# Attention scores on one NeuronCore: row maxima subtracted by ScalarE for half of the heads, the mask added by GpSimd for a quarter, roots by power on GpSimd, first stacks loaded alone

## What was changed

For odd heads ScalarE now subtracts: it writes maximum minus score, and the exponential takes that with a scale of -1. For heads 3, 7, 11 and 15 GpSimd adds the mask to the bias in F ahead of time, and TensorE's mask matmul is left out. GpSimd makes the inverse roots, by an add and a power; all Newton instructions of VectorE go. For the first sequence the second piece of both stacks is asked for only when the first piece has landed, and VectorE's statistics of sequences 1 and 2 come behind its work on q and k parts instead of ahead of it. In the last step the final norm's roots are made group by group.

```diff
+    POOL_MASKED = (3, 7, 11, 15)
+    AHEAD = 3
-        def newton_seed(dve, mv, nt, stats_sem, seed_sem, v0, s0, n):
...
-        def newton_round(dve, nt, step_sem, k):
...
+        CENTER_ENGINE = ('vec', 'act', 'vec', 'act')
...
             (sync queue)
-                for h0, h1, done in ((0, G, sm["first_in"]), (G, H, k_in[0])) if b == 0 else ((0, H, k_in[b % 2]),):
-                    sp.dma_start(kstack[0:KROWS, b % 2, h0:h1, :]...
+                h1 = G if b == 0 else H
+                sp.dma_start(kstack[0:KROWS, b % 2, 0:h1, :]...
...
+                if b == 0:
+                    sp.wait_ge(sm["first_in"], 16 * (NPARTS + 1))
+                    sp.dma_start(kstack[0:KROWS, 0, G:H, :]...
             (GpSimd)
+            def mask_scores(n, h):
+
+                r = (n * NG + h // G) % RING
+                pool.wait_ge(f_in[r], 16 * ((n * NG + h // G) // RING + 1))
+                pool.wait_ge(sm["maskb_ready"], n + 1)
+                z = F[:, r, h % G, :, :]
+                pool.tensor_tensor(out=z, in0=z, in1=maskb[:, n % 2, :, :], op=ALU.add
+                                   ).then_inc(sm["pool_masked"], 1)
+            def rstd_of(dst, var, done):
+
+                eps_added[0] += 1
+                pool.tensor_scalar(dst, var, EPS, None, ALU.add).then_inc(sm["eps_added"], 1)
+                pool.wait_ge(sm["eps_added"], eps_added[0])
+                pool.tensor_tensor(out=dst, in0=dst, in1=exponent[:, :].to_broadcast(list(dst.shape)),
+                                   op=ALU.pow).then_inc(done, 1)
...
             (ScalarE)
                 for h0, h1, done in ((0, G, sm["first_in"]), (G, H, q_in[0])):
+                    if h0:
+                        act.wait_ge(sm["first_in"], 16 * (NPARTS + 1))
...
-                                     ACT.Exp).then_inc(sm["probs_ready"], 1)
+                                     ACT.Exp, scale=(-1.0 if center_engine(h) == "act" else 1.0)
+                                     ).then_inc(sm["probs_ready"], 1)
+
+            def center(n, h):
+
+                r = (n * NG + h // G) % RING
+                act.wait_ge(sm["scores_read"], H * n + h + 1)
+                for t in range(QT):
+                    z = F[:, r, h % G, t, :]
+                    last = nc.scalar.activation(z, z, ACT.Identity, bias=mx[:, n % 2, t, h:h + 1], scale=-1.0)
+                last.then_inc(sm["act_centered"], 1)
...
+                    c, at = item((H * n + h - 1) // H, 0), (h - 1) % H
+                    if c is not None and center_engine(at) == "act":
+                        center(c, at)
             (VectorE)
-            EARLY = 3 * QT
-            stats1(QT, EARLY)
             for k, w in enumerate((1, 0)):
...
+            stats1(QT, EARLY)
             stats1(EARLY, B * QT)
-            newton_seed(...); newton_steps(...)
...
+                if h in POOL_MASKED:
+                    dve.wait_ge(sm["pool_masked"], len(POOL_MASKED) * n + POOL_MASKED.index(h) + 1)
...
                         scores(c, h)
-                        if h >= 1:
+                        if h >= 1 and center_engine(h - 1) == "vec":
                             center(c, h - 1)
-                        if h == H - 1:
+                        if h == H - 1 and center_engine(h) == "vec":
                             center(c, h)
             (TensorE)
-                mm(bank[:, :], idb[:, :], maskb[:, n % 2, :, :].rearrange("p t s -> p (t s)"),
-                   start=True, stop=False)
+                on_pe = h not in POOL_MASKED
+                if on_pe:
+                    mm(bank[:, :], idb[:, :], maskb[:, n % 2, :, :].rearrange("p t s -> p (t s)"),
+                       start=True, stop=False)
                 for t in range(QT):
                     last = mm(bank[:, t * S:(t + 1) * S], qstack[0:KROWS, n % 2, h, t * P:(t + 1) * P],
-                              kstack[0:KROWS, n % 2, h, :], start=False, stop=(t == QT - 1))
+                              kstack[0:KROWS, n % 2, h, :], start=not on_pe, stop=(not on_pe or t == QT - 1))
```

More of the change, by code:

```diff
@@ L37, in cond_seq_kernel @@
     NPARTS = 3
+    POOL_MASKED = (3, 7, 11, 15)
+    AHEAD = 3
     KROWS = NPARTS * NPARTS * HD
+    EARLY = 3 * QT
     LAG = 4
@@ L44, in cond_seq_kernel @@
     ROUND = 12582912.0
-    ROUNDS = 3
-    MAGIC = float(0x5F3759DF)
     qparts_dram = nc.dram_tensor("qparts_dram", [2, NPARTS, HD, H, S], bf16).ap()
@@ L79, in cond_seq_kernel @@
         st1 = sb("st1", [P, B * QT, 6])
+        exponent = sb("exponent", [P, 1])
         mv1 = sb("mv1", [P, B * QT, 2])
-        nt1 = sb("nt1", [P, 4, B * QT])
+        rstd1 = sb("rstd1", [P, B * QT])
         z1 = sb("z1", [P, 2, QT, D])
@@ L105, in cond_seq_kernel @@
         mv2 = sb("mv2", [P, 2, QT, 2])
-        nt2 = sb("nt2", [P, 4, QT])
+        rstd2 = sb("rstd2", [P, QT])
         z2 = sb("z2", [P, QT, D])
@@ L127, in cond_seq_kernel @@
         mv3 = sb("mv3", [P, B * QT, 2])
-        nt3 = sb("nt3", [P, 4, B * QT])
+        rstd3 = sb("rstd3", [P, B * QT])
         nmr3 = sb("nmr3", [P, B * QT])
@@ L155, in cond_seq_kernel @@
             emb_x emb_sin emb_exp emb_silu ada_mm ada_ready dom_ready wsel_mm wsel_ready
-            stats1 y1_seed nt1_step z1_ready t1_done x1T_ready x1bT_ready qkp_done qk_ready
+            exponent_set eps_added stats1 rstd1_ready z1_ready t1_done x1T_ready x1bT_ready qkp_done qk_ready
             rest_ready part2_ready parts_ready
-            vp_done v_ready maskb_ready scores_done scores_read centered
+            vp_done v_ready maskb_ready scores_done scores_read vec_centered act_centered pool_masked
             nan_ready turned probs_ready ctx_done ctxA_ready tc_done rsum_fixed rsum_inv
-            ctxn_ready tc2_done ctxT_ready o_done x2_ready stats2 y2_seed nt2_step z2_ready
+            ctxn_ready tc2_done ctxT_ready o_done x2_ready stats2 rstd2_ready z2_ready
             t2_done hT_ready ff1_done u_ready th_ready g_ready ff2_done x3_ready dn_done hid_ready
-            ghid_ready eo_done eo_ready up_done st3_step y3_seed nt3_step y_step y_ready
+            ghid_ready eo_done eo_ready up_done st3_step rstd3_ready y_step y_ready
             nmr_ready y_norm last_step last_ready
@@ L188, in using, with center_engine, centered_by @@
             return (s // H, s % H // G) if 0 <= s < B * H and s % G == 0 else None
-        def newton_seed(dve, mv, nt, stats_sem, seed_sem, v0, s0, n):
[L192 to L200, removed]
-        def newton_round(dve, nt, step_sem, k):
[L204 to L222, removed]
+        CENTER_ENGINE = ('vec', 'act', 'vec', 'act')
+        def center_engine(h):
+            return CENTER_ENGINE[h % len(CENTER_ENGINE)]
+        def centered_by(k):
+            period = len(CENTER_ENGINE)
+            by = center_engine(k)
+            each = CENTER_ENGINE.count(by)
+            return sm[by + "_centered"], k // period * each + CENTER_ENGINE[:k % period + 1].count(by)
         @block.sync
@@ L278, in _ @@
                 sp.wait_ge(parts_out[1], 16 * NPARTS * (b + 1))
-                for h0, h1, done in ((0, G, sm["first_in"]), (G, H, k_in[0])) if b == 0 else ((0, H, k_in[b % 2]),):
-                    sp.dma_start(kstack[0:KROWS, b % 2, h0:h1, :].rearrange("p h s -> p (h s)"),
-                                 kparts_dram[b % 2].rearrange("j i d h s -> (j i d) (h s)")[:, h0 * S:h1 * S]
-                                 ).then_inc(done, 16)
+                h1 = G if b == 0 else H
+                sp.dma_start(kstack[0:KROWS, b % 2, 0:h1, :].rearrange("p h s -> p (h s)"),
+                             kparts_dram[b % 2].rearrange("j i d h s -> (j i d) (h s)")[:, 0:h1 * S]
+                             ).then_inc(sm["first_in"] if b == 0 else k_in[b % 2], 16)
                 if b >= 1:
@@ L289, in _ @@
                                      ).then_inc(q_in[b % 2], 16)
+                if b == 0:
+                    sp.wait_ge(sm["first_in"], 16 * (NPARTS + 1))
+                    sp.dma_start(kstack[0:KROWS, 0, G:H, :].rearrange("p h s -> p (h s)"),
+                                 kparts_dram[0].rearrange("j i d h s -> (j i d) (h s)")[:, G * S:H * S]
+                                 ).then_inc(k_in[0], 16)
                 for g in range(2 if b == 0 else 1, NG):
@@ L310, in _ @@
         def _(pool):
+            pool.memset(exponent[:, :], -0.5).then_inc(sm["exponent_set"], 1)
             pool.memset(vaug[:, :, :, :, :], 0.0).then_inc(sm["ones_set"], 1)
@@ L335, in qk_part3, with rstd1_out, rstd2_out, rstd3_out @@
                                    op=ALU.subtract).then_inc(sm["parts_ready"], 1)
+            def mask_scores(n, h):
[5 more added lines that the diff above has]
+                                   ).then_inc(sm["pool_masked"], 1)
+            eps_added = [0]
+            def rstd_of(dst, var, done):
[4 more added lines that the diff above has]
+                                   op=ALU.pow).then_inc(done, 1)
+            def rstd1_out(t0, t1):
```

(81 more changed lines are left out.)

## The computation

```python
def _ln(x):
    return (x - mean(x)) / jnp.sqrt(var(x) + EPS)
scale, shift = split(silu(_sin_emb(timestep)) @ W_ada + b_ada)
x = _ln(src) * (1.0 + scale) + shift
q, k, v = heads(x @ Wq + bq), heads(x @ Wk + bk), heads(x @ Wv + bv)
scores = einsum('bhqd,bhkd->bhqk', q / sqrt(8), k) + attention_bias     # (8, 16, 256, 256)
scores = jnp.where(src_mask, -jnp.inf, scores)
ctx = einsum('bhqk,bhkd->bhqd', softmax(scores), v)
x = x + (ctx @ Wo + bo)
x = x + _gelu2((_ln(x) * g2 + beta2) @ W1 + b1) @ W2 + b2
# adapter: down projection, gelu, the expert of domain_id, domain embedding, up projection
hidden = up(expert(gelu(x @ down_W.T + down_b)))
return _ln(hidden + x) * ln_gamma + ln_beta
```

## Baseline

| | us |
|---|---|
| median of 3 runs | 304.12 (301.9 to 310.0) |
| the profiled execution, time | 302.5 |
| its span | 300.3 |
| VectorE busy | 257.3 (86%) |
| TensorE busy, matmuls | 249.0 (83%) |
| ScalarE busy | 145.7 (49%) |
| GpSimd busy | 28.7 (10%) |
| GpSimd, one float32 add or subtract of 128x512 (L328) | 1.163 |
| share of VectorE in the chain that ended last | 63% |
| first matmul of scores starts at | 30.14 |
| last subtraction of a maximum ends at | 255.79 |

### Its profile

How to read it: one execution, slowest core, us unless ns; L and a number is a source line. 1 busy time by engine, 2 the same in 40 slices (tenths; PEclk the granted TensorE clock), 3 DMA queues, 4 the chain that set the end, 5 groups by cost and what they waited for, 6 DMA issues and landing times.

```text
span 300.3 us, 6069 instructions
## 1 busy us (share of the span) xinstructions
PE 249.0 (83%) x1928; PEld 175.2 (58%) x1928; DVE 257.3 (86%) x1195; ACT 145.7 (49%) x286; POOL 28.7 (10%) x40
## 2 busy tenths in 40 slices
PE   0450977898899989998999899989998999899950
PEld 0340644576567756675767576757665776565720
DVE  4592799499999999999999999999999899574556
ACT  3400445274555555645655465546564536655050
POOL 2000110030011001100110011002000000200032
PEclk9999999799999999999999999999999999999575
DMA  5969978967993897389649945994697000000012
GB/s 141 334 186 226 301 223 199 341 204 206 271 329 117 178 331 221 106 197 337 197 132 229 336 136 141 210 347 137 195 260 231 1 2 0 3 1 0 2 52 87
DMA packets 55603, 53.70 MB, mean 179 GB/s; under 512 B 4546, under 2 KB 53987, under 8 KB 54564
## 3 DMA queue, kind: packets, MB, share of 16 engines
q1 hardware_dynamic: 54956, 52.53, 61.9%
q10 hardware_dynamic: 616, 0.79, 1.0%
HBM read 45.97 MB, written 7.34 MB: 177 GB/s over the span
## 4 chain that ended last, share of the span: by engine, by line
DVE 63%; PE 17%; DMA 10%; issue 6%; SPq 2%; ACT 1%; ACTq 0%; POOL 0%; DVEq 0%
DVE F L662 24%; DVE F L674 18%; DMA qstack<-qparts_dram 5%; PE bank L851 4%; DMA x_sb<-in_x 3%; PE bank L1040 3%; DVE u L754 2%; DVE u L741 2%; DMA qparts_dram<-parts 2%; PE bank L983 2%; PE bank L973 2%; DVE nt L209 1%; PE bank L889 1%; PE bank L920 1%; DVE z L733 1%
## 5 line engine op out<-in xcount | busy, mean ns | idle before, releaser
L438 ACT ACTIVATE PT<-bank 128x512 f32<-128x512 f32 x128 | 75.6, 598 | 79.7 <-PE bank L851 79.7
L662 DVE CUSTOM_DVE_ANT_0 F<-bank,F 128x256 f32<-128x256 f32 x256 | 97.2, 415 | 13.0 <-PE bank L892 13.0
L674 DVE TENSOR_SCALAR F<-F,mx 128x256 f32<-128x256 f32 x256 | 85.4, 377 | 0.0
L851 PE MATMUL bank<-idf,F 128*128 128x128 f32 x512 | 77.5, 274 | 0.3 <-ACT PT L438 0.2
L889 PE MATMUL bank<-maskb,idb 128*128 128x512 bf16 x128 | 50.1, 392 | 20.6 <-DMA qstack<-qparts_dram 10.9
L851 PEld LDWEIGHTS bank<-idf,F 128*128 128x128 f32 x512 | 60.4, 141 | 3.1 <-DVE F L674 0.9
L892 PE MATMUL bank<-kstack,qstack 72*128 72x256 bf16 x256 | 50.3, 278 | 0.0
L892 PEld LDWEIGHTS bank<-kstack,qstack 72*128 72x128 bf16 x256 | 25.6, 100 | 18.3 <-issue 1.4
L920 PE MATMUL bank<-PT,vaug 128*32 128x256 f32 x512 | 34.3, 385 | 0.0
L889 PEld LDWEIGHTS bank<-maskb,idb 128*128 128x128 bf16 x128 | 12.6, 98 | 36.7 <-issue 19.1
L662 DVE DVE_READ_ACCUMULATOR2_ANT mx<- 128x1 f32 x256 | 20.4, 80 | 0.0
(11 more groups left out here) (116 smaller groups left out, 299.6 us busy)
## 6 DMA issues: line engine op xcount, KB each, us to landing
F<-in_fside SPq DMA_DIRECT2D x32, 1024.0 KB, 12.6
kparts_dram<-parts SPq DMA_DIRECT2D x24, 192.0 KB, 2.4
kstack<-kparts_dram SPq DMA_DIRECT2D x7, 576.0 KB
qstack<-qparts_dram SPq DMA_DIRECT2D x21, 192.0 KB
qparts_dram<-parts SPq DMA_DIRECT2D x7, 192.0 KB, 2.8
x_sb<-in_x SPq DMA_DIRECT2D x8, 128.0 KB, 6.1
out<-x_sb SPq DMA_DIRECT2D x3, 256.0 KB, 2.3
mask_sb<-in_mask SPq DMA_DIRECT2D x8, 64.0 KB, 9.8
```

What stands on the lines that cost most here:

```text
L438: nc.scalar.activation(PT[:, k % NPT, :, :], ZB[k % 2][:, :].rearrange("p (t q) -> p t q", t=QT), ACT.Exp).then_inc(sm["probs_ready"], 1)
L662: last = nc.vector.tensor_tensor_reduce(out=F[:, r, h % G, t, :], in0=SB[h % 2][:, t * S:(t + 1) * S], in1=F[:, r, h % G, t, :], scale=1.0 ...
L674: last = nc.vector.tensor_scalar(z, z, mx[:, n % 2, t, h:h + 1], None, ALU.subtract)
L851: return mm(dst, src, idf[:, :], start=start, stop=stop, is_transpose=True)
```

## On the chip

The changed kernel takes 286.49 us (median of 4 runs, 282.97 to 291.35) against 305.80 (4 runs, 301.9 to 310.0). The ratio, taken from the executions in which TensorE's clock was undisturbed, is 0.936, with a 95% interval of 0.919 to 0.952: faster by 6.4%. The profiled execution took 282.97 us, with a span of 281.2 us where before it was 300.3.

The account below looks back on a forecast made before the run. The prediction took VectorE to bound the steady part before and TensorE after the change. From 302.5 us it took 19 in the steps, 5 at the start and 3 at the end: 275.5, so 276 us, range 264 to 289.

Parts of the forecast that it names:

- The bound passes from VectorE to TensorE: In the steady steps: VectorE falls to about 22 us, TensorE keeps 25.8 and bounds, ScalarE at 24.4 only 1.4 below.
- A step of 26.5 us, 2.5 less: Steady step of 16 heads: 29.0 us falls to 26.5 with some waits; over 7.5 steps this gives 19 us.
- A pass of ScalarE: In a steady step: ScalarE gains 16 passes over 128x256 at 499 ns, 8.0 us more, 24.4 in all.
- A mask matmul: In a steady step: TensorE loses four mask matmuls of 0.38 us, 1.5 us, and keeps 25.8.
- Five us at the start: First sequence: removing VectorE's wait for a later sequence's x and loading the first piece alone should give 5 us.
- Three us at the end: Final norm: the last root, from 293.34 to 297.46 us, becomes two GpSimd instructions, which should give 3 us.
- The sum: Whole kernel: 302.5 less 19 in the steps, 5 at the start and 3 at the end, 275.5 us.
- The way to a slower time: Steady steps: exponentials queue behind ScalarE's subtractions, 30 us a step, 306 us in all; slower by over 2% had chance 0.02.

## Review

### Why the prediction was right, and where its terms were off

**The outcome and its main cause.** The kernel went from 305.80 to 286.49 us, a ratio of 0.936 (0.919 to 0.952), because half of VectorE's subtractions went to ScalarE. VectorE was busy 28.5 of the 29.0 us that a step of 16 heads took, and is busy 21.8 of 25.5 now. With those subtractions put back on VectorE and all else kept, the step took 28.25 us and the kernel 307.5 us (306.2 for the kernel before on that chip), so the gain was gone. The forecast was 276 us with a range of 264 to 289; it lay 7 us below the profiled execution (282.97).

**The bound passes from VectorE to TensorE: right.** TensorE is busy 98.5% of the new step, and 99.2% with all sixteen mask matmuls back on it, when the step grew by 0.5 us. With every mask matmul left out the step fell from 25.5 to 24.25 us, while ScalarE's list was the same. But it was only 1.25 us for 12 matmuls, so VectorE and ScalarE, with some 22 us of work each, and the load of the next stacks stand right behind.

**A step of 26.5 us, 2.5 less: too little.** It took 25.5, 3.5 less. VectorE came to 21.8 us, as forecast (22). Two terms were priced by a row's mean, and that mean counts time in which the next instruction already runs. A pass of ScalarE has a mean of 501 ns, as forecast (499), but added only 0.34 us of busy time; ScalarE came to 21.9 us a step and not to 24.4, so it stood 3.2 us below TensorE and not 1.4. A mask matmul was priced at 0.38 us, 1.5 us for four, and two traces give 0.17 us each. TensorE's busy time was nonetheless 25.1 and not 25.8 us: with all sixteen mask matmuls back, the same matmuls as in the kernel before were busy 25.8 us a step where they had been 27.3. The means of their large rows did not change (272, 382 and 385 ns), so the likeliest reading, which no run tested, is that they overlap more when they follow one another more closely. From the first scores of the second sequence to the last subtraction the two traces differ by 201.8 - 178.4 = 23.4 us, where the forecast had 19.

**Five us at the start: wrong, it was 1.** The forecast took away VectorE's wait for a later sequence's x and loaded the first stacks alone. The first scores did come 6.5 us earlier (23.68 against 30.14), 5.5 of it from loading the first stacks alone. The step that failed was to count an earlier first sequence as an earlier end. The scores of the second sequence wait for that sequence's q stack, and TensorE took them up at 53.01 instead of 54.02 us. The write of its q parts to DRAM was asked for 2.3 us earlier, but took 5.1 us instead of 3.4. With the stacks loaded together again the scores began at 29.22 us, the second sequence at 52.78, and the span was 281.6 us against 281.2.

**Three us at the end: wrong in sign, it cost 5.3.** From VectorE's last subtraction to the end of the span it was 44.5 us before and is 49.8. The 3 us themselves did come: from the end of the last statistics to VectorE's last instruction it was 4.2 us with thirteen instructions for a root, and is 1.2 with two. But the forecast counted instructions and not where they stand in GpSimd's list. The roots of the middle groups come behind two gamma and beta passes that wait for ScalarE, so VectorE idled 11.64 us with its statistics ready, and the last statistics, behind that in its list, ended 12.3 us after the start of ScalarE's last copy of the transposed x, where it had been 7.0. From that copy to the end of the span it was 14.0 us before and 16.7 after, and 13.0 with these roots moved ahead of the passes: 3.7 us for two lines.

The other 2.6 us lie ahead of that copy, and the two timelines of TensorE place them. About 1.2 us is work that TensorE still had to do when VectorE had finished, as one expects where TensorE bounds the steps: its transposes of the last context began 5.3 us behind the last subtraction, 4.1 before. About 1.7 us is the clock: it was 0.50 of full from 245 to 247 us, the lower of its two levels, where in the kernel before it stood at 1.00 in the same part of the program. The first two lines below are of the changed kernel, the last two the same work in the kernel before:

```profile
243.90 1.29 PE L1044 MATMUL bank<-hid,wsel 32*32 32x256 f32 x4
245.12 3.40 PE L1007 MATMUL bank<-u,wts_sb 128*128 128x256 f32 x8
...
267.06 1.04 PE L1020 MATMUL bank<-hid,wsel 32*32 32x256 f32 x4
268.03 1.99 PE L983 MATMUL bank<-u,wts_sb 128*128 128x256 f32 x8
```

Some 0.3 us was gained back behind it.

**The sum.** Measured between the two profiled spans: 1.0 at the start and 23.4 in the steps gained, 5.3 at the end lost, together 19.1 us; forecast were 5, 19 and 3. That the time fell inside the range is in part luck: the steps gave 4 us more than forecast, and the ends 12 us less.

**The way to a slower time: did not happen.** The fear was that exponentials queue behind ScalarE's subtractions and everything runs in turn. In 108 us ScalarE waited for maxima before subtractions 3.6 us in all. Transposes and exponentials follow four heads behind, which fits, but no run changed that distance. The forecast's sum for this way was also off: 30 us a step for 7.5 steps gives 310 us, and 302 less the gains at both ends, where it had 312 and 306.

**What the forecast left out.** GpSimd's adds can hold up VectorE's subtractions, and the forecast put that at nothing. With GpSimd masking four heads of 16 the subtractions had a mean of 350 ns in the steady part (388 before); with seven they took 530 ns, the step 26.5 us and the kernel 298.6 us. The trace of the kernel before had the sign of it, GpSimd's subtraction of the q and k parts and two of VectorE's subtractions at the same time, 1.58 us for a pair that takes 0.61 otherwise:

```profile
175.38 1.16 POOL L328 TENSOR_TENSOR qk_rest<-qkf,parts 128x512 f32<-128x512 f32 x1 [6.05 <-ACT parts L415]
175.36 1.58 DVE L674 TENSOR_SCALAR F<-F,mx 128x256 f32<-128x256 f32 x2
```

Why four adds in a step mostly miss VectorE's subtractions was not tried.

### What to carry to other kernels

When a bound engine is relieved, price what the next one gains or loses by how its busy time changes between two traces, not by the mean of a row (0.34 us against 0.50 for ScalarE, 0.17 against 0.38 for TensorE here), and ask whether it is one engine or three within a few per cent; here even 12 matmuls less were worth 1.25 us a step. An earlier start only counts if the next load that everybody waits for also comes earlier: 6.5 us became 1.0 here. In an engine's fixed list, work that others wait for goes ahead of work that itself waits: two lines cost 3.7 us at the end, and GpSimd's adds were cheap only as long as they did not meet VectorE's subtractions.

### What was unexpected of the hardware

- VectorE's subtraction of 128x256 (tensor_scalar, SBUF to SBUF) takes 0.35 us alone, and up to 1.26 us while GpSimd adds in SBUF. VectorE's add with maximum, which reads a PSUM bank and one tensor in SBUF, stays at 0.42 us beside the same GpSimd work, and GpSimd's add has a mean of 1.17 to 1.19 us.
- GpSimd's power takes 0.71 us on 128x2, 1.02 on 128x4 and 1.98 on 128x10.
- Near the end of the kernel, where TensorE is busy almost without a gap, its clock goes to the lower level for a part that differs from one execution to the next: the same eight matmuls took 1.92 us in one trace and 3.71 in another. From the last subtraction to ScalarE's last copy of the transposed x it took 33.05 us in the one and 36.0 in the other, which hid most of a gain of 3.7 us.
